# A graph attention layer on one core: bias folded into shifted weights, and 18 gathered tiles parked in DRAM

### What is the reference?

```python
def gnn(x, edge_index, Ws, Wb, a_w, a_b):            # x is layernorm(x)
    v_src, v_tgt = edge_index
    for h in range(8):
        Wx = x @ Ws[h] + Wb[h]
        s = Wx[v_tgt] @ a_w[h, :d] + Wx[v_src] @ a_w[h, d:] + a_b[h]
        s = leaky_relu(s, 0.2)
        alpha = segment_softmax(s, v_tgt, n)
        outs.append(segment_sum(alpha[:, None] * Wx[v_src], v_tgt, n))
    return stack(outs, axis=1).reshape(n, -1)

x = x + gnn(layernorm(x), (src, dst), Ws, Wb, a_w, a_b)
x = x + ffn(layernorm(x), w_up, w_down)              # two quantised products, 512 -> 64 -> 512
```

### What does the change do?

1. The bias matmul of each tile goes. With the mean over the 512 inputs taken from each column of W and bias/512 added, the columns of the new W sum to the bias; a layernormed row sums to zero, so a row with 1 added to each element, times the new W, gives the old product plus the bias. TensorE takes the means (four matmuls of f32), VectorE makes the shift, GpSimd adds it to W chunk by chunk, ScalarE makes the high part chunk by chunk between groups of the first pass. The 1 goes into the source table.
2. 18 of the 52 late tiles (every third from tile 28) are gathered in the first pass into three buffers (`row`, unused until then), stored to DRAM (`x_kept`) and read back in the projection by SyncE's queue instead of by a gather.
3. The early gathers wait for the progress of the first pass (`lo1_done`), one for every two tiles.
4. A source gather has a counter of its own, so that a tile's normalisation waits for its own row and not for the four of the group.

The diff, without declarations of the parts that go and some renamed semaphores:

```diff
@@ -89,11 +89,14 @@
     YS = 8
     FS = 4
     XS = 28
+    KEPT = [t for t in range(XS, ET) if t % 3 == 1]
+    STAGES = 3
     NB = FULL + TN
     NG1 = NT // GR
     assert EP * ET == E and H * DH == D and C * P == D and FULL == NT - 2
 
     rows = nc.dram_tensor("edge_rows", (P * ET + P, RW), F32, kind="Internal").ap()
+    x_kept = nc.dram_tensor("x_kept", (P, len(KEPT), D), F32, kind="Internal").ap()
     dst_table = nc.dram_tensor("dst_table", (N, H), F32, kind="Internal").ap()
     src_table = nc.dram_tensor("src_table", (N, SW), F32, kind="Internal").ap()
     last_tail = nc.dram_tensor("last_tail", (N - P * (N // P), 1), I32, kind="Internal").ap()
@@ -294,8 +292,11 @@
         var_ready = sem("var_ready")
         std1_ready = sem("std1_ready")
         tables_ready = sem("tables_ready")
+        x_back = [sem(f"x_back{i}") for i in range(3)]
+        staged = [sem(f"staged{i}") for i in range(STAGES)]
+        x_kept_in = [sem(f"x_kept_in{i}") for i in range(STAGES)]
         x_got2 = [sem(f"x_got2_{i}") for i in range(XS)]
-        src_got = [sem(f"src_got{i}") for i in range(2)]
+        src_got = [[sem(f"src_got{i}_{r}") for r in range(GR)] for i in range(2)]
         dst_got = [sem(f"dst_got{i}") for i in range(2)]
         normed = sem("normed")
         scored = sem("scored")
@@ -396,6 +397,10 @@
                 return mB[:].rearrange("p h q -> p (h q)")[:, (i - 24) * D:(i - 23) * D]
             return (tailrow, fixrow)[i - 26][:, 0:D]
 
+        def stage(k):
+
+            return row[:, k // GR, k % GR, 0:D]
+
         def qm_tile(b, k):
 
             return (vbuf, carry)[b][:, k, :]
@@ -459,23 +464,21 @@
                 sp.dma_start(tab[0:FULL * P, :].rearrange("(p j) w -> p j w", j=FULL), sbt[:, 0:FULL, :]).then_inc(done, 16)
                 sp.dma_start(tab[FULL * P:N, :], sbt[P - TN:P, FULL, :]).then_inc(done, 16)
 
-            sp.wait_ge(bparts_ready, 1)
-            for k in range(3):
-                sp.dma_start(brow[k:k + 1, :], bpart[:, k, :]).then_inc(brow_in, 16)
-
             def rows_store(G, b):
                 sp.wait_ge(group_done, G + 1)
-                sp.dma_start(rows_v[:, bass.ds(G * GR, GR), :], row[:, b, :, :]).then_inc(rows_out[b], 16)
-
-            for b in range(2):
-                rows_store(b, b)
-
-            for q in range(QS):
-                load(2 * q, q, x_got4)
-            with sp.Fori(1, NG // 2 - 1) as i:
-                for b in range(2):
-                    rows_store(2 * i + b, b)
-            rows_store(NG - 2, 0)
+                sp.dma_start(rows_v[:, G * GR:G * GR + GR, :], row[:, b, :, :]).then_inc(rows_out[b], 16)
+
+            for k in range(STAGES):
+                sp.wait_ge(x_kept_in[k], 16 * len(KEPT[k::STAGES]))
+            for G in range(NG - 1):
+                rows_store(G, G % 2)
+                for i, t in enumerate(KEPT):
+                    if 3 * G <= t - XS < 3 * G + 3:
+                        sp.wait_ge(normed, max(t - XS, KEPT[i - 3] if i >= 3 else 0) + 1)
+                        sp.dma_start(x_slot(t), x_kept[:, i, :]).then_inc(x_back[i % 3], 16)
+                if G == 2:
+                    for q in range(QS):
+                        load(2 * q, q, x_got4)
             sp.wait_ge(most_done, 1)
             sp.dma_start(rows_v[:, ET - GR:ET - 2, :], row[:, 1, 0:GR - 2, :]).then_inc(rows_out[1], 16)
             sp.wait_ge(most_done, 2)
@@ -484,14 +487,15 @@
             sp.dma_start(rows_v[:, ET - 1, :], row[:, 1, GR - 1, :]).then_inc(rows_out[1], 16)
 
             sp.wait_ge(last_ready, 1)
-            sp.dma_start(last_tail.rearrange("n o -> o n"), last_sb[P - 1:P, FULL:NB]).then_inc(tail_put, 16)
+            sp.dma_start(last_tail.rearrange("n o -> o n"), last_sb[P - 1:P, FULL:NB]).then_inc(tail_moved, 16)
 
             for q in range(QS, YS):
                 if q == QS:
                     sp.wait_ge(normed, ET)
+                    sp.wait_ge(fix_got, 16)
                 load(2 * q, q, x_got4)
-            sp.wait_ge(tail_put, 16)
-            sp.dma_start(last_end[P - TN:P, 0:1], last_tail).then_inc(tail_in, 16)
+            sp.wait_ge(tail_moved, 16)
+            sp.dma_start(last_end[P - TN:P, 0:1], last_tail).then_inc(tail_moved, 16)
 
             def store(q, b):
                 sp.wait_ge(o_ready, q + 1)
@@ -551,10 +555,23 @@
                 gp.indirect_dma_start(x_slot(t), None, x, bass.IndirectOffsetOnAxis(ap=gather_i[:, t // GR, 1, t % GR:t % GR + 1], axis=0),
                                       bounds_check=lim_nodes, oob_is_err=False).then_inc(x_got2[t % XS], 16)
 
+            def stage_x(i):
+                t, k = KEPT[i], i % STAGES
+                wait(gp, x_kept_in[k], 16 * (i // STAGES))
+                gp.sem_inc(pool_gate, 1)
+                gp.indirect_dma_start(stage(k), None, x, bass.IndirectOffsetOnAxis(ap=gather_i[:, t // GR, 1, t % GR:t % GR + 1], axis=0),
+                                      bounds_check=lim_nodes, oob_is_err=False).then_inc(staged[k], 16)
+
+            def keep_x(i):
+                k = i % STAGES
+                gp.wait_ge(staged[k], 16 * (i // STAGES) + 16)
+                gp.sem_inc(pool_gate, 1)
+                gp.dma_start(x_kept[:, i, :], stage(k)).then_inc(x_kept_in[k], 16)
+
             def gather_src(G, b):
                 for r in range(GR):
                     gp.indirect_dma_start(ssrc[:, b, r, :], None, src_table, bass.IndirectOffsetOnAxis(ap=gather_i[:, G, 1, r:r + 1], axis=0),
-                                          bounds_check=lim_nodes, oob_is_err=False).then_inc(src_got[b], 16)
+                                          bounds_check=lim_nodes, oob_is_err=False).then_inc(src_got[b][r], 16)
 
             def gather_dst(G, b):
                 for r in range(GR):
@@ -564,31 +581,40 @@
 
             gp.wait_ge(idx_ready, 1)
             gp.sem_inc(pool_gate, 1)
-            for t in (0, 1, 2, 3, 8, 9, 10, 11):
+            for t in range(GR):
                 gather_x(t)
 
-            gp.wait_ge(Whi_ready, 1)
-            gp.tensor_tensor(Wlo[:], Wsb[:].rearrange("p c h d -> p c (h d)"), Whi[:].bitcast(F32), ALU.subtract).then_inc(Wlo_ready, 1)
-
-            gp.wait_ge(bias_in, 32)
-            gp.sem_inc(pool_gate, 1)
-            ch.link(gp.tensor_copy(bpart[:, 0, :], wbb[0:1, :]))
-            ch.link(gp.tensor_tensor(brest[:], wbb[0:1, :], bpart[:, 0, :], ALU.subtract))
-            ch.link(gp.tensor_copy(bpart[:, 1, :], brest[:]))
-            ch.link(gp.tensor_tensor(brest[:], brest[:], bpart[:, 1, :], ALU.subtract))
-            gp.tensor_copy(bpart[:, 2, :], brest[:]).then_inc(bparts_ready, 1)
-
+            gp.wait_ge(shift_ready, 1)
+            for c in range(C):
+                w = Wsb[:, c, :, :].rearrange("p h d -> p (h d)")
+                gp.tensor_tensor(w, w, vbuf[:, 0, :], ALU.add).then_inc(shifted, 1)
             gp.wait_ge(gcol_ready, 1)
             ch.link(gp.memset(gates[:], -BIG))
             gp.tensor_copy(gates[:, :, :, 1:GR + 1],
                            gcol[:].rearrange("p (g s) -> p g s", s=GR).unsqueeze(2).to_broadcast([P, NG, H, GR])).then_inc(gates_ready, 1)
+
             gp.wait_ge(wts_ready, 1)
+            gp.wait_ge(fill_out, 16)
+            gp.wait_ge(prod2_ready, C)
+            early = (8, 9, 10, 11, 12, 13, 14, 15, 4, 5, 6, 7, *range(20, XS))
+            for n, t in enumerate(early):
+                gp.wait_ge(lo1_done, 6 + 2 * n)
+                gp.sem_inc(pool_gate, 1)
+                gather_x(t)
+            gp.wait_ge(Whi_ready, C)
+            gp.tensor_tensor(Wlo[:], Wsb[:].rearrange("p c h d -> p c (h d)"), Whi[:].bitcast(F32), ALU.subtract).then_inc(Wlo_ready, 1)
             gp.wait_ge(Wlo_ready, 1)
-            gp.wait_ge(bparts_ready, 1)
-            gp.wait_ge(fill_out, 16)
-            gp.sem_inc(pool_gate, 1)
-            for t in (4, 5, 6, 7, *range(12, XS)):
-                gather_x(t)
+            for n in range(GR):
+                gp.wait_ge(lo1_done, 6 + 2 * (len(early) + n))
+                gp.sem_inc(pool_gate, 1)
+                gather_x(16 + n)
+            for i in range(len(KEPT)):
+                gp.wait_ge(lo1_done, min(8 + 2 * (len(early) + GR) + 3 * i, NT - 4))
+                stage_x(i)
+                if i > 1:
+                    keep_x(i - 2)
+            keep_x(len(KEPT) - 2)
+            keep_x(len(KEPT) - 1)
 
             for b in range(2):
                 if b == 0:
@@ -607,7 +633,8 @@
                 gather_src(G, b)
                 gather_dst(G, b)
                 for t in range(XS + 3 * (G - 2), min(XS + 3 * (G - 1), ET)):
-                    gather_x(t)
+                    if t not in KEPT:
+                        gather_x(t)
 
             ch.link(gp.memset(fixrow[:], 0.0))
             gp.wait_ge(rows_out[0], 16 * (NG // 2))
@@ -671,12 +698,13 @@
 
             group1(-1, 1)
 
-            for c in range(C):
-                act.wait_ge(W_in[c], 16)
```

(54 more changed lines are left out.)

### Where does the old version spend its time?

How to read it: one execution, slowest core, us unless ns; L and a number is a source line. 1 busy time by engine, 2 the same in 40 slices (tenths; PEclk the granted TensorE clock), 3 DMA queues, 4 the chain that set the end, 5 groups by cost and what they waited for, 6 DMA issues and landing times. The chain is left out here.

```text
span 751.9 us, 11981 instructions
## 1 busy us (share of the span) xinstructions
PE 583.7 (78%) x2920; PEld 397.7 (53%) x2920; DVE 599.8 (80%) x1759; ACT 498.1 (66%) x1093; POOL 361.0 (48%) x354
## 2 busy tenths in 40 slices
PE   1989995789999999999999991166656566666665
PEld 1666774567776777777666770133333333333332
DVE  7888998568777887688776973389888899888996
ACT  3577886445555555555555621499888898998994
POOL 5873000777777777777777401633322333322300
PEclk9999997699999999999999995555555555555555
DMA  8899761035445333543344223658787777787722
GB/s 244 276 331 342 223 211 39 5 103 179 138 130 158 117 102 103 161 141 102 102 138 149 90 87 147 168 152 246 238 249 234 233 237 242 243 247 231 221 86 100
DMA packets 44722, 130.56 MB, mean 174 GB/s; under 512 B 15679, under 2 KB 15679, under 8 KB 42265
## 3 DMA queue, kind: packets, MB, share of 16 engines
q1 hardware_dynamic: 26536, 86.48, 33.7%
q0 software_dynamic: 18160, 43.82, 21.9%
HBM read 87.25 MB, written 43.37 MB: 174 GB/s over the span
## 5 line engine op out<-in xcount | busy, mean ns | idle before, releaser
L634 POOL DMA_INDIRECT row<-edge_rows,last_sb x78 | 78.2, 1003 | 157.3 <-DVE negm L1372 128.9
L891 PE MATMUL bank_pair<-Whi,xThi 128*128 128x512 f32 x320 | 134.8, 421 | 4.1 <-DVE vbuf L1234 3.7
L556 POOL DMA_INDIRECT ssrc<-src_table,gather_i x80 | 86.5, 1082 | 90.0 <-DMA src_table<-src_tab 64.5
L892 PE MATMUL bank_pair<-Wlo,xThi 128*128 128x512 f32 x320 | 127.9, 400 | 0.0
L701 ACT ACTIVATE xThi<-bank_pair 128x512 fp32r<-128x512 f32 x80 | 47.5, 594 | 109.9 <-PE bank_pair L873 109.9
L561 POOL DMA_INDIRECT sdst<-dst_table,gather_i x80 | 88.4, 1105 | 24.4 <-issue 24.1
L895 PE MATMUL bank_pair<-Whi,xTlo 128*128 128x512 f32 x320 | 87.7, 396 | 0.0
L958 PE MATMUL bank_pair<-identF,vbuf 128*128 128x128 f32 x160 | 39.3, 427 | 60.4 <-ACT vbuf L768 60.4
L958 PEld LDWEIGHTS bank_pair<-identF,vbuf 128*128 128x128 f32 x160 | 31.4, 223 | 77.6 <-ACT vbuf L768 44.7
L891 PEld LDWEIGHTS bank_pair<-Whi,xThi 128*128 128x128 f32 x320 | 61.1, 191 | 18.3 <-issue 5.4
L958 PE MATMUL bank_pair<-identF,carry 128*128 128x128 f32 x160 | 39.1, 426 | 38.3 <-ACT carry L768 38.3
(11 more groups left out here) (266 smaller groups left out, 1372.1 us busy)
## 6 DMA issues: line engine op xcount, KB each, us to landing
x_in<-in_x SPq DMA_DIRECT2D x59, 512.0 KB, 4.8
edge_rows<-row SPq DMA_DIRECT2D x19, 1056.0 KB, 4.0
out<-prod SPq DMA_DIRECT2D x39, 512.0 KB, 3.7
xg<-in_x SPq DMA_DIRECT2D x19, 512.0 KB, 4.9
ssrc<-src_table,gather_i POOLq DMA_INDIRECT x80, 2.6
sdst<-dst_table,gather_i POOLq DMA_INDIRECT x80
row<-edge_rows,last_sb POOLq DMA_INDIRECT x78, 3.7
Wsb<-in_L_gnn_Ws SPq DMA_DIRECT2D x4, 256.0 KB, 6.6
```

The source lines that it names most:

```text
L556: gp.indirect_dma_start(ssrc[:, b, r, :], None, src_table, bass.IndirectOffsetOnAxis(ap=gather_i[:, G, 1, r:r + 1], axis=0), bounds_check= ...
L634: gp.indirect_dma_start(rg_pair(a)[:, k, :], None, rows, bass.IndirectOffsetOnAxis(ap=where, axis=0), bounds_check=lim_rows, oob_is_err=Fa ...
L891: pe.matmul(ps[:], hi, Whi[:, c, :], start=(c == 0), stop=False)
L892: pe.matmul(ps[:], hi, Wlo[:, c, :], start=False, stop=False)
```

### How long did it take before?

| | before |
|---|---|
| median of three runs | 752.63 us |
| the profiled execution, its time | 753.63 us |
| its span in the trace | 751.9 us |
| TensorE, VectorE, ScalarE, GpSimd busy | 78%, 80%, 66%, 48% |
| granted TensorE clock, mean of the span | 0.786 |
| first pass: last tile's low part (L1011) ends | 118.9 us |
| first source gather (L556) begins | 129.6 us |
| last source gather (L556) begins | 417.1 us |

### Faster or slower?

The edit cost 9.1% of the run time.

The changed kernel takes 822.86 us (median of 4, 820.07 to 824.9), the kernel before 754.52 us in the same comparison: ratio 1.0905, interval 1.085 to 1.0959. It is 68 us slower. The prediction had 765 us, range 745 to 785, and gave slower by over 1% a chance of 0.62.

The account below looks back on a forecast made before the run. TensorE and GpSimd, both full, were taken to bound the projection at 15.2 us a group. The sum was 752.6 + 40 (seam) - 25 (projection) = 767 us; likeliest 765 us, range 745 to 785.

Parts of the forecast that it names:

- the projection: Projection stage: without the bias matmul and one gather of eleven, GpSimd's group takes 13.8 us, TensorE's 13.9; about 25 us gained.
- the seam: Between first pass and projection: 18 parked tiles delay the first source gather from 129.6 to about 170 us, 40 us more.
- the turns run one after the other: Parked tiles on GpSimd's queue: each gather needs the store issued just before it, so 4.5 us for each tile.
- A faster outcome: If a parked tile's store lands in 2 us: turns of 3.3 us, seam 21 us longer, time about 746 us.
- The third parked gather: At the seam: it waits for tile 62 of the first pass and goes at 98.5 us.
- the shift of the weights: Ahead of the first pass: four matmuls in full precision add some 3 us, about given back by the paced gathers.
- The pacing of the early gathers: First pass: the paced gathers give back about as much as the weights' shift costs, some 3 us.
- The counter for each source gather: Source gathers: the counter for each gather hides behind other work, with no term in the sum.

### Why was the prediction wrong in size and right in direction?

**Main cause.** Parking 18 tiles in DRAM made the kernel slower. Without it, all else of the change kept, the kernel takes 751.8 us, level with the 752.0 us before; with it 822.9 us. Of those 71 us, the experiments give back 40 by storing each parked tile one turn earlier, and 10 more by letting SyncE's queue not stand before a read. 21 us stay with both cures, 15 of them in the seam.

The prediction added 40 us in the seam and took off 25 in the projection, and so put the time at 765 us. The seam was 27 us worse and the projection 30 us worse, which together are nearly all of the 58 us by which it missed. That the kernel would be slower followed from the right mechanism, the seam; only its margin over a gain that did not come was far too small.

**Right: the turns run one after the other.** The prediction said that a gather into one of the three buffers needs the store issued just before it, and so that the parked tiles put off the first source gather. The trace shows just this. The first source gather moved from 129.6 to 197.0 us, and with the same gathers and stores in another order it went at 159.6. A faster outcome was to come if a store landed in 2 us; 3.3 was measured.

**Mis-sized: the seam, 40 us forecast, 67 measured** (both as the delay of the first source gather). Three parts. A turn was put at 4.5 us from a store estimated to land in 3.2 us. Stores of parked tiles landed in 2.3 to 7.1 us, 3.3 in the median, so the estimate of the landing was good, but a quiet turn took 5.1 us: gather's issue 1.04, and 4.05 from the store's issue to the next gather, 0.8 more than the landing. The first turns, beside the loads of the first pass, took 7.9 and 9.0 us, since their stores landed in 6.1 and 7.1. Fifteen turns took 83.6 us and not 67.5: 16 us. The third parked gather went at 108.35 us and not at 98.5: 10 us, nearly all from the late first pass. The last landing and store gave 1 more. The Trainium skill, "DMA: Bandwidth & Descriptors", section "Anatomy of one DMA — SWDGE (gpsimd) path", gives about 2.0 us fixed plus bytes over 436 GB/s; for 256 KB that is an estimate of 2.6 us. The trace has 3.3 us in the median for a store just behind a gather of the same size, and 2.3 us for the last one, which had no gather beside it; both are far below a turn.

**Mis-sized: the shift of the weights, 3 us forecast and taken to cancel.** The 3 us rested on no row, and the time after it was not priced. The four matmuls of full precision took 6.1 us, and VectorE and the second group stood behind them: the pass resumed at 30.7 us and not at 22.2, and ended 10 us later. The pacing of the early gathers did not give it back; with no tile parked the pass still ended 8.3 us late.

**Failed: the projection, 25 us of gain forecast, 5 us of loss measured.** The prediction took GpSimd and TensorE for the two limits and freed both. TensorE did get faster, by more than the 0.32 us a tile forecast: 3.25 us for 3.70. The step that failed is that the stage would run at the pace of these two, with no third wait. Waits did come. One is shown by an experiment, one is read from the traces, and the stage's start cost 5.8 us more, where TensorE stood for VectorE and VectorE for the first target rows, at a granted clock of 0.63 to 0.71: 15.1 us from the second tile to the fourth, 9.4 before, 9.1 with no tile parked.
1. SyncE's queue. It holds the stores of rows and the reads of parked tiles in one order. Three counters served the reads, so a read waited until the tile three before it in the list, nine tiles before, was normalised: tile 28 in the fourth group's turn. The queue stood for 31.9 us at one such read, and the next store of rows stood behind it; VectorE waited 24.4 us in all for rows buffers. With six counters alone this wait was gone and the stage fell from 312.6 to 299.2 us. The wait stands in the diff (`KEPT[i - 3]`), and the prediction did not follow it. That every transfer in flight needs a counter of its own is also what the Trainium skill says in "DMA: Bandwidth & Descriptors", section "Why a DMA increments its semaphore by 16 and not by 1"; its price here was the wait in an ordered queue. No run here lets two transfers in flight share a counter, so none shows what that would do.
2. The latency of the table gathers. With both cures the stage takes 300.8 us, with no parked tile and eleven gathers a group 296.9. From the fifth group on both need 14.6 us a group. So the gather taken from GpSimd's eleven bought nothing. The trace suggests the reason: a group's table gathers may start only when the second group ahead of it is normalised, and from there to the scores it is 15.7 us, more than TensorE's 13.1; TensorE waited 18.5 us in all for VectorE, 3.7 before. This was read from the trace and not tested by an experiment, so it stays open. The wait was there before, 44.1 us of VectorE in 15 waits for target rows, but TensorE was then busy for 49.5 of 50 us and lost nothing by it; the prediction did not price it.

**The counter for each source gather** stayed hidden in the sum, as forecast. With no tile parked the seam is 20.8 us for 20.5. In the changed kernel the first low part came 3.9 us sooner after the first source gather (5.2 us for 9.1), but the stage's start then lost more than that. What the counter does in the rest of the projection no run tells apart.

### What carries over to other kernels?

Before work is moved through a staging buffer, write down for one turn which completion each issue waits for: with n buffers and the store k turns behind the gather, a gather needs the store issued n - k turns before it in the queue. At 3 - 2 = 1 that is the store just issued, and nothing hides its landing (5.1 us a turn); at 3 - 1 = 2 another gather and store stand between (2.6 us). A wait put into an ordered queue holds back all that stands behind it, so check for each new wait whether it can be later than the next entry's. And where two engines are full, freeing both gives the gain only down to the next chain of waits: look in the trace for engines that wait without cost today (here VectorE, 44.1 us before the change), and price that chain first.

### What did the runs show of the hardware that was not expected?

- A DMA of 256 KB that GpSimd issues lands in 3.3 us in the median, but from its issue to the next gather it is 4.05 us. Beside the first pass's loads the changed kernel has 6.9 and 7.9 us for the same.
- Four matmuls of f32, 128x512, take 6.1 us, and show as eight records in the trace; the twelve 128x512 matmuls of a tile in the projection start 0.23 us apart.
- The bias matmul of three rows cost its tile 0.45 us (3.70 to 3.25), more than the 0.32 us between it and the next start: it also began 1.03 us after the start of the four matmuls ahead of it, where the next tile now begins after 0.93.
